# Masked attention on one Trainium2 core: the two query halves regrouped as tiles 0, 1, 6, 7 and tiles 2 to 5

**Trace summary.** One profiled execution on the slowest core, in us unless ns is written; L12 is line 12 of the kernel. 1 busy time (PEld: TensorE's weight loads), 2 busy tenths in 40 slices (PEclk: granted clock), 3 DMA queues, 4 the chain that ended last, 5 costly groups with the idle time before them and its releaser, 6 DMA issues.

```text
span 2821.9 us, 43695 instructions
## 1 busy us (share of the span) xinstructions
PE 2387.4 (85%) x15729; PEld 903.7 (32%) x15830; DVE 1862.1 (66%) x2692; ACT 1748.3 (62%) x3591; POOL 939.5 (33%) x1573
## 2 busy tenths in 40 slices
PE   2489988988988999889989989978989988989934
PEld 1222222322312344444434444322223423422414
DVE  6588987787697665446445545568987687687420
ACT  1158877776666755445545545547877777777721
POOL 5063022273245346428415115004013213213223
PEclk9689999999999999999999999989999999999967
DMA  2332012212321321441331221111112312312304
GB/s 71 128 124 71 26 32 68 83 32 85 90 74 60 109 61 51 120 115 32 101 93 44 66 75 61 44 48 48 39 31 84 106 38 82 106 29 67 93 27 156
DMA packets 151383, 202.52 MB, mean 72 GB/s; under 512 B 23472, under 2 KB 103216, under 8 KB 150992
## 3 DMA queue, kind: packets, MB, share of 16 engines
q1 hardware_dynamic: 132768, 138.83, 16.3%
q0 software_dynamic: 17536, 59.58, 6.7%
q10 hardware_dynamic: 864, 1.30, 0.1%
HBM read 138.17 MB, written 57.93 MB: 69 GB/s over the span
## 4 chain that ended last, share of the span: by engine, by line
PE 32%; DVE 8%; ACT 5%; SPq 3%; DMA 3%; issue 2%; POOL 1%; ACTq 0%; POOLq 0%; DVEq 0%
PE bank L1014 11%; DVE small L1319 7%; PE unit L895 5%; PE bank L873 4%; ACT PB L1160 3%; PE bank L870 2%; PE bank L871 2%; PE bank L1077 2%; PE bank L1067 1%; SPq L1656 1%; DMA RK<-rk_parts 1%; DMA XSB<-x_sorted 1%; SPq L1659 1%; PE bank L968 1%; PE bank L1026 1%
## 5 line engine op out<-in xcount | busy, mean ns | idle before, releaser
L1319 DVE TENSOR_REDUCE small<-unit 128x1 f32<-128x1024 f32 (+7 forms) x1536 | 1587.5, 1064 | 610.9 <-PE unit L898 359.0
L1160 ACT ACTIVATE PB<-bank 128x512 f32<-128x512 f32 (+2 forms) x2816 | 1431.2, 573 | 680.4 <-PE bank L873 315.4
L895 PE MATMUL unit<-RK 61*128 61x512 bf16 (+4 forms) x2783 | 872.1, 374 | 163.5 <-DVE small L1319 103.5
L1014 PE MATMUL bank<-PB,VP 128*32 128x512 f32 (+3 forms) x5632 | 778.3, 585 | 14.0 <-ACT PB L1160 8.0
L873 PE MATMUL bank<-RK 64*128 64x512 bf16 x2048 | 678.1, 387 | 72.6 <-ACT PB L1160 39.2
L895 PEld LDWEIGHTS unit<-RK 61*128 61x128 bf16 (+1 forms) x2816 | 210.4, 95 | 620.9 <-DVE small L1319 298.1
L873 PEld LDWEIGHTS bank<-RK 64*128 64x128 bf16 x2048 | 154.2, 94 | 504.6 <-ACT PB L1160 325.5
L1542 POOL CAST small<-small 128x8 bf16<-128x8 f32 x192 | 37.5, 195 | 745.2 <-DVE small L1319 661.8
L871 PE MATMUL bank<-RK 128*128 128x512 bf16 (+3 forms) x751 | 246.5, 330 | 4.7 <-ACT SC L1131 0.7
L870 PE MATMUL bank<-RK 128*128 128x512 bf16 (+3 forms) x717 | 233.9, 329 | 7.3 <-ACT SC L1131 2.1
L1580 POOL DMA_INDIRECT WX<-in_experts,WI x108 | 103.6, 959 | 305.3 <-DVE XSB L1439 155.8
(11 more groups left out here) (177 smaller groups left out, 2077.7 us busy)
## 6 DMA issues: line engine op xcount, KB each, us to landing
RK<-q_parts SPq DMA_DIRECT2D x128, 96.0 KB
RK<-k_parts SPq DMA_DIRECT2D x128, 96.0 KB
RK<-rq_parts SPq DMA_DIRECT2D x48, 192.0 KB
RK<-rk_parts SPq DMA_DIRECT2D x48, 192.0 KB
q_parts<-SC SPq DMA_DIRECT2D x32, 256.0 KB, 2.9
k_parts<-SC SPq DMA_DIRECT2D x32, 256.0 KB, 2.8
XSB<-x_sorted SPq DMA_DIRECT2D x40, 192.0 KB, 3.6
y_sorted<-XSB SPq DMA_DIRECT2D x40, 192.0 KB, 2.3
```

The lines of the kernel that those rows point to most:

```text
L895: p = e.matmul(unit[k // 2 - 2][:, c0:c1], slot(L, u, 0, 0, rows)[:, 128 * qt:128 * qt + 128], slot(L, u, 1, 0, rows)[:, c0:c1], start=Tru ...
L1014: p = e.matmul(bank[k][32 * j:32 * j + 32, c0:512], VP[:, 8 * (pr // 8) + kt, 9 * h:9 * h + 32], prob(L, t)[:, c0:512], start=(kt == 0), s ...
L1160: e.activation(prob(L, t)[:, c0:512], bank[k][:, c0:512], ACT.Exp, scale=LAYERS[L].scale).then_inc(bank_free[k], 1)
L1319: e.tensor_reduce(small[:, u % 4, qt:qt + 1], unit[k // 2 - 2][:, 0:128 * (qt + 1) if LAYERS[L].causal else 1024], AX.X, ALU.max, negate=T ...
```

**Timings so far.**

| | us |
|---|---|
| median of 3 runs | 2827.06 |
| lowest and highest | 2821.28, 2832.66 |
| profiled execution, own time | 2823.65 |
| its span | 2821.9 |
| TensorE busy in the span | 2387.4 (85%) |
| VectorE busy | 1862.1 (66%) |
| ScalarE busy | 1748.3 (62%) |

**Reference program.**

```
q, q_rope = x @ W_q, rotary(x @ W_q_rope)         # 16 heads of 8; 32 rotary columns shared by all heads
k, k_rope = c_kv @ W_k_up, rotary(c_kv @ W_k_rope)
scores = (q k^T + q_rope k_rope^T) / sqrt(40)
scores = where(key > query, -inf, scores)
attn = softmax(scores) @ v ;  out = attn @ W_o
```

**Modification.** The halves of the queries in layer 1 become query tiles 0, 1, 6, 7 (half 0) and 2, 3, 4, 5 (half 1). Half 0 now has key tiles 0 to 7 with 512, 384, 256, 256, 256, 256, 256 and 128 columns, and half 1 has key tiles 0 to 5 with 512, 512, 512, 384, 256 and 128. That is 28 mains and 7 av steps for a pair. The columns of all mains together stay the same. Where the columns of a half are not one run in the queries' buffer, the matmul takes them as a strided operand or is made in two pieces (`pieces`). The spread of half 0 goes to two places in W, and the sums go with two DMAs. The planner gets other costs for the av steps and the score steps, and deals eight units to seven score steps.

```
-            self.mains = [(kt, hh, qh, max(0, 128 * kt - 512 * qh)) for kt in range(8) for hh in range(2)
-                          for qh in range(kt // 4, 2)]
+            self.tiles_of = ((0, 1, 6, 7), (2, 3, 4, 5))
+            self.mains = [(kt, hh, qh, 128 * sum(q < kt for q in self.tiles_of[qh])) for kt in range(8) for hh in range(2)
+                          for qh in range(2) if kt <= self.tiles_of[qh][-1]]
...
-        n = -(thirds // 3)
-        thirds += 4 if h >= 0 and LAYERS[halves[h][0]].causal else 3
-        n += thirds // 3
-        take_units.append(units[thirds // 3 - n:thirds // 3])
+        n = sevenths // 7
+        sevenths += 8 if h >= 0 and LAYERS[halves[h][0]].causal else 7
+        take_units.append(units[n:sevenths // 7])
...
-        P.do("spread", L, pr, total=P.count(("spread", pr % 2), 80), after=t)
+        P.do("spread", L, pr, total=P.count(("spread", pr % 2), 96 if L == 1 else 80), after=t)
...
-        av_end[L, gg] = P.spend("PE", t, AV_US)
+        widest = max(512 - LAYERS[L].mains[(4 * gg + i) % LAYERS[L].n2][3] for i in range(4))
+        av_end[L, gg] = P.spend("PE", t, 0.15 + widest / 600)
...
-                pe = max(pe, P.free[k]) + (0.22 if not ly.causal else 0.3 + (512 - c0) / 2400)
+                pe = max(pe, P.free[k]) + (0.22 if not ly.causal else 0.12 + (512 - c0) / 1200)
...
+            def pieces(qh, c0, *tensors):
+                def cut(t, o):
+                    if qh:
+                        return [t[:, c0:512] if o else t[:, 256 + c0:768]]
+                    if c0 >= 256:
+                        return [t[:, c0:512] if o else t[:, 512 + c0:1024]]
+                    if c0:
+                        return [t[:, c0:256], t[:, 256:512] if o else t[:, 768:1024]]
+                    return [t.rearrange("p (a c) -> p a c", c=256)[:, 0:2 if o else 4:1 if o else 3, :]]
+                return list(zip(*(cut(t, i == 0) for i, t in enumerate(tensors))))
...
-                    e.matmul(bank[k][:, c0:512], slot(L, u, 1)[:, ks], slot(L, u, 0)[:, qs], start=True, stop=False)
-                    p = e.matmul(bank[k][:, c0:512], slot(L, u, 3)[:, ks], slot(L, u, 2)[:, qs], start=False, stop=not diag)
+                    for first, (o, q0, q2) in enumerate(pieces(qh, c0, bank[k], slot(L, u, 0), slot(L, u, 2))):
+                        mask = diag and not first
+                        e.matmul(o, slot(L, u, 1)[:, ks], q0, start=True, stop=False)
+                        p = e.matmul(o, slot(L, u, 3)[:, ks], q2, start=False, stop=not mask)
+                        if mask:
+                            p = e.matmul(bank[k][:, c0:c0 + 128], identb[:, :], maskb[:, 128:256], start=False, stop=True)
...
-                        e.dma_start(heads_of(b)[8 * h:8 * h + 8, 512 * qh:512 * qh + 512], o[32 * j:32 * j + 8, :]).then_inc(spread_sem[pr % 2], 16)
-                    e.dma_start(DEN[b, 2 * (pr % 8):2 * (pr % 8) + 2, :].rearrange("h (a q) -> (h a) q", a=2),
-                                o[8:128:32, :]).then_inc(spread_sem[pr % 2], 16)
+                        e.dma_start(half_of(L, qh, heads_of(b)[8 * h:8 * h + 8, :]),
+                                    half_as(L, qh, o[32 * j:32 * j + 8, :])).then_inc(spread_sem[pr % 2], 16)
+                    if LAYERS[L].causal:
+                        for qh in range(2):
+                            e.dma_start(half_of(L, qh, sums), half_as(L, qh, o[32 * qh + 8:128:64, :])).then_inc(spread_sem[pr % 2], 16)
+                    else:
+                        e.dma_start(sums.rearrange("h (a q) -> (h a) q", a=2), o[8:128:32, :]).then_inc(spread_sem[pr % 2], 16)
```

More of the change, by code:

```diff
@@ L28 @@
 LEAD = 26
-SIDE, PACE, AV_US = 2, 0.5, 1.0
+SIDE, PACE = 2, 0.5
 Step = namedtuple("Step", "kind a banks n more")
@@ L142, in __init__ @@
         else:
+            self.tiles_of = ((0, 1, 2, 3), (4, 5, 6, 7))
             self.mains = [(kt, hh, qh, 0) for kt in range(8) for hh in (1, 0) for qh in range(2)]
@@ L468, in order_of_work @@
     groups = [(ly.number, q) for ly in LAYERS for q in range(ly.tiles // 4)]
-    thirds, take_units = 0, []
+    sevenths, take_units = 0, []
     for h in range(-LEAD, len(halves)):
-        n = -(thirds // 3)
-        thirds += 4 if h >= 0 and LAYERS[halves[h][0]].causal else 3
-        n += thirds // 3
-        take_units.append(units[thirds // 3 - n:thirds // 3])
+        n = sevenths // 7
+        sevenths += 8 if h >= 0 and LAYERS[halves[h][0]].causal else 7
+        take_units.append(units[n:sevenths // 7])
     pair_end = {(L, t // LAYERS[L].n2): h for h, (L, t) in enumerate(halves)}
@@ L788, in heads_of, with half_of, half_as @@
             return toks(W, b).rearrange("p a b -> p (a b)")
+        def half_of(L, qh, rows):
+            if not LAYERS[L].causal:
+                return rows[:, 512 * qh:512 * qh + 512]
+            return rows[:, 256:768] if qh else rows.rearrange("p (a c) -> p a c", c=256)[:, 0:4:3, :]
+        def half_as(L, qh, rows):
+            return rows.rearrange("p (a c) -> p a c", c=256) if LAYERS[L].causal and not qh else rows
         def rates_of(b):
@@ L863, in main @@
                 u = 2 * (t // ly.n2) + hh
-                qs, ks = slice(512 * qh + c0, 512 * qh + 512), slice(128 * kt, 128 * kt + 128)
-                diag = ly.causal and kt // 4 == qh
+                ks, diag = slice(128 * kt, 128 * kt + 128), ly.causal and kt in ly.tiles_of[qh]
                 if kt == 0:
@@ L869, in main @@
                 if ly.causal:
-                    e.matmul(bank[k][:, c0:512], slot(L, u, 1)[:, ks], slot(L, u, 0)[:, qs], start=True, stop=False)
-                    p = e.matmul(bank[k][:, c0:512], slot(L, u, 3)[:, ks], slot(L, u, 2)[:, qs], start=False, stop=not diag)
-                else:
-                    p = e.matmul(bank[k][:, :], slot(L, u, 1, 0, 64)[:, ks], slot(L, u, 0, 0, 64)[:, qs], start=True, stop=True)
-                if diag:
-                    p = e.matmul(bank[k][:, c0:c0 + 128], identb[:, :], maskb[:, 128:256], start=False, stop=True)
+                    for first, (o, q0, q2) in enumerate(pieces(qh, c0, bank[k], slot(L, u, 0), slot(L, u, 2))):
[4 more added lines that the diff above has]
+                            p = e.matmul(bank[k][:, c0:c0 + 128], identb[:, :], maskb[:, 128:256], start=False, stop=True)
+                else:
+                    p = e.matmul(bank[k][:, :], slot(L, u, 1, 0, 64)[:, ks], slot(L, u, 0, 0, 64)[:, 512 * qh:512 * qh + 512],
+                                 start=True, stop=True)
                 p.then_inc(bank_full[k], 1)
@@ L1014, in tensor @@
                         p = e.matmul(bank[k][32 * j:32 * j + 32, c0:512], VP[:, 8 * (pr // 8) + kt, 9 * h:9 * h + 32],
-                                     prob(L, t)[:, c0:512], start=(kt == 0), stop=(kt == (3 + 4 * qh if ly.causal else 7)))
+                                     prob(L, t)[:, c0:512], start=(kt == 0), stop=(kt == (ly.tiles_of[qh][-1] if ly.causal else 7)))
                     p.then_inc(av_done if s.more["done"] else bank_full[k], 1)
@@ L1686, in sync @@
                         after_w(g, L, b)
+                    sums = DEN[b, 2 * (pr % 8):2 * (pr % 8) + 2, :]
                     for j in range(4):
                         h, qh = 2 * (pr % 8) + j // 2, j % 2
-                        e.dma_start(heads_of(b)[8 * h:8 * h + 8, 512 * qh:512 * qh + 512], o[32 * j:32 * j + 8, :]).then_inc(spread_sem[pr % 2], 16)
-                    e.dma_start(DEN[b, 2 * (pr % 8):2 * (pr % 8) + 2, :].rearrange("h (a q) -> (h a) q", a=2),
-                                o[8:128:32, :]).then_inc(spread_sem[pr % 2], 16)
+                        e.dma_start(half_of(L, qh, heads_of(b)[8 * h:8 * h + 8, :]),
[5 more added lines that the diff above has]
+                        e.dma_start(sums.rearrange("h (a q) -> (h a) q", a=2), o[8:128:32, :]).then_inc(spread_sem[pr % 2], 16)
                 elif kind == "rate_in":
```

**Predicted.** The prediction took TensorE alone to bound layer 1. Av steps saved 22.7 us, score matmuls cost 1.5, the clock brought the gain to 21.5 us: 2827.06 - 21.5 = 2805.5 us, range 2789 to 2821.

**After the run.** Faster: a run takes 1.2% less time than it did.

In runs side by side the changed kernel took 2790.43 us in the median of four (2785.6 to 2810.58), and the kernel before 2828.83, also of four; the ratio is 0.9884 with a 95% interval of 0.9838 to 0.9929. Six more runs on another chip gave 2793.64 against 2832.93 us, a ratio of 0.9864 (0.9841 to 0.9887). The gain is 33 to 39 us, where 21.5 were forecast; 2790.4 lies in the stated range, near its lower end. The profiled execution took 2787.22 us, 36.4 less than that of before.

The account below looks back on a forecast made before the run.

Parts of the forecast that it names:

- likeliest case: Whole kernel: the summed terms hold, 2805.5 us, with its own range of 2796 to 2813; chance 0.70.
- larger gain: Layer 1: half of TensorE's waits on VectorE and for rotary parts go too, 23 us, giving 2782; chance 0.05.
- av term: Layer 1's av steps on TensorE: 6.37 to 5.66 us a pair, 0.71 less, 22.7 us for 32 pairs.
- floor of narrow steps: Av steps of four narrow strips in layer 1: 0.565 us each, with 0.78 us as upper bound.
- rival of a smaller gain: Layer 1: narrow av steps stay at 0.78 us or fall beside slower VectorE reductions; 9 us at most, 2818; chance 0.17.
- The score matmuls: Layer 1: twelve more matmuls a pair at some 4 ns, 0.05 us a pair, 1.5 us for the layer.
- The slower rival: Layer 1 score matmuls: each of twelve added ones shows its 0.099 us weight load; 15 us more, 2842; chance 0.08.
- ScalarE's exponentials: Layer 1: 0.66 us more a pair, 21 us for the layer, hidden behind TensorE.
- SyncE's queue: Layer 1's spreads: six DMAs in place of five, 0.52 us more each, covered by 3.4 us before the next send.
- the wait neither grows nor eats the saving: Layer 1 pairs needing rotary parts: TensorE's wait stays unchanged; entered at nothing, 1 us either way for each of nine.
- The clock: Layer 1: TensorE's rate of 0.98 adds a little to the saving, from 21.2 to 21.5 us.
- Another order of the side work: Rival for all layers: new planner costs and shorter pairs move side work, 8 us either way; no chance of its own.

Follow-up runs that it names:

- e3: Changed kernel with the av steps of key tiles 4 and 5 widened to 512 and 424 columns, av sum as long as before: 2809.64 us, ratio 0.992.
- e4: Changed kernel with each one-run main of 256 columns made in two pieces of 128, 24 more matmuls a pair: 2796.86 us, ratio 0.9878.
- e1: Kernel before with only the planner's new cost formulas for av and score steps: ratio 0.9986.
- e2: Changed kernel with the planner's old costs for av and score steps: ratio 0.9881.
- e9: Kernel before with `LEAD` 24 in place of 26: 2790.87 us, ratio 0.9851.
- e10: Changed kernel with `LEAD` 24 in place of 26: 2787.41 us, ratio 0.9831.

**Why the prediction was right, and what it missed.**

**How far it was right.** 2790.4 us lies 1.4 us inside the stated range and below the likeliest case's own 2796 to 2813. The mechanism of the av steps was right. That the time stayed in the range is in part luck: over the whole layer the av steps brought less than the 22.7 us entered (by e3's timings 10 to 16 us, with intervals that reach 24), and the other 17 to 29 us of the gain came from terms entered at nothing or nearly so. Of the larger gain (2782, a chance of 0.05) one half came true, that on the rotary waits (29.4 to 15.3 us), and the other did not (VectorE, 17.1 to 19.7).

**The av term held in a quiet pair.** 0.71 us a pair was forecast and each step length came out within 0.01 us; e3 shows that it counts in full in a quiet pair. Over the layer it is 15 to 19.5 us of the 22.7 by the profiles, and 10 to 16 by the timings, so a quiet pair times 32 was probably too much.

**The floor of narrow steps** was taken at 0.565 us and is 0.56 to 0.57. The rival of a smaller gain is out in that form. Its other form, that a narrow step saves nothing beside something slower, may hold for part of the pairs, since e3's whole is less than 32 times its pair; no run shows for which.

**The score matmuls**: 4 ns each were entered, 2.5 measured (e4). The slower rival, weight loads in the open, is refuted.

**ScalarE's exponentials** were to cost 21 us more over the layer; its busy time there grew by 13.7 us (439.5 to 453.3), since busy time of overlapping instructions counts once (384 of 256 columns at 382 ns each would be 146.7 us, and are 138.5 busy), and no wait for them appeared in the quiet pair.

**SyncE's queue** was to carry 0.52 us more a spread, hidden by 3.4 us. Its six DMAs take 0.85 us more (1757.87 to 1762.04 us, 4.17 in place of 3.32). In the quiet pair 3.2 us are left ahead of the next send; at the next spread the send follows at once (1796.76 us):

```profile
1757.87 3.00 SPq L1718 DMA_DIRECT2D W<-OS  x4
1760.91 1.13 SPq L1722 DMA_DIRECT2D sums<-OS  x2
1765.27 1.52 SPq L1742 DMA_DIRECT2D RK<-nms  x2
```

**The step that failed** is "the wait neither grows nor eats the saving" for rotary parts, entered at nothing with 1 us either way. The wait is the fetch's 13.5 us less the work planned between the fetch and the pair's first unit. I had compared only the av steps in that stretch. With 14 score steps to a pair in place of 12 the unit comes after more of them (5.25 in place of 4.5: the fetch waits for the pair three before to end, two pairs ahead, and 26 units are 1.625 pairs). The chain and the timeline at such a pair, for the earlier trace rows:

```profile
1610.10 0.71 SPq L1684
...
1619.17 4.32 DMA RK<-rk_parts
```

```profile
1623.54 0.29 PE L923 MATMUL unit<-RK 128*128 128x128 bf16 x1 [2.23 <-DMA RK<-rk_parts]
```

The fetch still takes 13.4 us, and TensorE waits 2.23 us in place of 3.05. In six such pairs the waits fell from 2.8 to 3.5 us down to 2.1 to 2.7, and a 6.6 us one at 1260 us became 1.3. Such a pair gained far more than 0.98 us, here first of before and then of the changed kernel, each from the end of one such wait to the end of the next:

```profile
1643.30:1670.67 27.37, 23.83 (x151) 10.13 (x155) 11.85 (x16) 12.15 (x27) 3.45 (x10) 0.87 0.24 76
```

```profile
1623.54:1647.77 24.23, 21.77 (x174) 10.87 (x175) 11.94 (x16) 12.48 (x31) 3.45 (x10) 0.93 0.29 87
```

It is 3.14 us shorter: 0.98 as a quiet pair, 0.90 in the wait at its end (3.21 to 2.31 us), and 1.26 more, for which the clock is the likely cause: the granted shares 0.87 and 0.93 allow up to 0.13 x 27.37 - 0.07 x 24.23 = 1.9 us.

**The clock** was entered with 0.3 us. The column before the last two is the granted clock: 0.87 and 0.93. TensorE's granted clock fell to the lower level for a while at most of its waits over 2 us (not at one of 2.81 us at 1445.6 us in before), in layer 1 for 37.5 us before and 23.9 after, which is worth up to 13.6 / 2 = 6.8 us. A second profile of the changed kernel had 34.1, so part of this is chance.

**The account of layer 1** (32.3 us shorter), by the two profiles: av -22.7, score matmuls +1.0 (12 x 2.5 ns x 32), rotary and key parts 32.0 to 21.5 = -10.5, clock up to -6.8, POOL's maxima +9.4 (2.3 to 11.7), VectorE's +2.6 (17.1 to 19.7). That sums to -27.0 and leaves 5.3 us. The account does not close: the 0.27 us a quiet pair that is not av would be 8.6 us in 32 pairs, e3 gives the av steps 15 to 19.5 us here and not 22.7, and two profiles of one kernel differ by 4.5. In the chain of before a piece for an exponential stood at 1793.9 us, and none stands in that of after; that this is those 0.27 us was not tried by itself.

**"Another order of the side work"** came true in both directions within its 8 us: layers 0 and 2 moved by 1.4 and -5.6 us, and e1, with new costs alone, had -5.9 behind layer 1 as well (958.0 us), but came to layer 1 4.4 us later and took 4.6 us longer in it. e2, with the old costs, had 970.7 us behind layer 1, 12.4 more than the changed kernel. So the costs do move that part. W never blocked the spread.

**What the forecast could not claim** is that the change is worth its av steps. e9 and e10 show that its gain depends on where the units stand: 33 to 39 us with `LEAD` 26, some 3.5 to 6 with 24. In e10 and e9 layer 1 differs by 6.0 us, and outside it e10 is 4.7 us longer. The busy times differ by 13.0 us, but 95 and 73 matmuls are missing from these two traces, so that figure is rough. Where all of the 22.7 us of av go in that pair of kernels is open. Waits for POOL and for ScalarE's writes to its scratch buffer are longer in e10's list, its quiet pair has a second piece of VectorE in the chain, and it has 3.4 us more of the lower clock, but none of these was taken away there. No run has 23 or 25, so what the change is worth when each kernel has its own best constant isn't known.

**What to carry to other kernels.**

Count what a matmul group costs by its widest column strip: four strips side by side cost the longest, and lists that leave two strips with double work pay for it (1.63 against 2 x 0.57 us here). When the number of steps in a unit of work changes, recount every distance that is given in steps: here the fetch's head start grew as a by-product and brought a good part of the gain (between the kernels without the rotary fetches 17 us are left of 33 to 39), and the kernel before got as much from one constant. Before a change is credited with its gain, try the kernel before with the nearest scheduling constants moved.

**What the runs showed that I had not expected.**

A stream of weight loads and 128-column matmuls stays at 0.06 us each even with 24 more of them in a pair (2.5 ns each). One constant, 26 to 24, was worth 42 us to the kernel before, where the sum of its rotary waits was 29.4 us and all waits of TensorE in layer 1 fell only from 59.8 to 50.0. By the profiles (34.8 us) 26.7 us are in layer 1: part is the lower clock behind such waits (37.5 us of it with 26, 17.1 with 24), part 0.42 us in a quiet pair. The other 8.1 lie outside it, where the constant holds too: layer 1 begins 7.0 us later, and what follows it is 15.1 us shorter (963.9 to 948.8); no run says why. And the same program's layer 1 differed by 4.5 us between two profiles whose lower-clock time differed by 10.2 us, about half of it, as the ratio of the two clocks asks.
